# Key stacks written by ScalarE instead of by DMA, and second-choice adds moved to GpSimd, in a two-layer transformer kernel

## The diff under test

The tile kst and its DMAs are gone: in every iteration ACT writes kz itself, with four activations per half that multiply by a mask of the head's partitions. The first half of the keys of iteration n + 2 is still handled at step 34 of iteration n; the second half moves from step 40 to step 6 of iteration n + 1, and out of the group ahead of attention. The unit m of half 0 moves from step 42 to 41. The second add of each chunk of yback moves from DVE to POOL, in both layers.

```diff
-        kst = [at(f"kst{i}", Z + 159744 + 2048 * i, [CHUNK], F32R) for i in range(2)]
...
+                if u == 6 and nxt:
+                    units.append((u, ("k", 1)))
                 if u == 7 and n >= 1:
                     units.append((u, ("o", 1)))
...
-                if u == 40 and nxt2:
-                    units.append((u, ("k", 1)))
-                if u in (42, 44) and nxt:
+                if u in (41, 44) and nxt:
                     units.append((u, ("m", int(u == 44))))
...
-        FRONT = [(0, ("k", 0)), (0, ("k", 1)), (0, ("q", 0)), (0, ("q", 1))]
+        FRONT = [(0, ("k", 0)), (0, ("q", 0)), (0, ("q", 1))]
...
-            def key_stacks(n, turn):
-
-                if n < 0 or n + 2 >= NIT:
-                    return
-                for half in range(2):
-                    wait(sp, "ring_sca", upto(n, ("k", half)), PER_SCA, turn)
-                    if turn is not None:
-                        sp.sem_inc(sem("sync_waited"), 1)
-                    wait(sp, "b_full", NB * n + (32 if half == 0 else NB), NB, turn)
-                    if turn is not None:
-                        sp.sem_inc(sem("sync_waited"), 1)
-                    for j in range(HPG):
-                        r = slice(32 * j, 32 * j + 32)
-                        sp.dma_start(kz[n % 2][r, j, half * CHUNK:(half + 1) * CHUNK].bitcast(F32),
-                                     kst[half][r, :].bitcast(F32)).then_inc(sem(f"kz_in{half}"), 16)
-
-            attention_iterations(sp, key_stacks)
...
-        def both_choices_vector(v, l, c):
+        def first_choice_vector(v, l, c):
 
             v.wait_ge(sem(f"back_{c}"), 16 * (l + 1))
             tiles = slice(TPC * c, TPC * (c + 1))
             nc.vector.tensor_tensor(xres[:, tiles, :], xres[:, tiles, :], yback[l][:, tiles, 0, :],
                                     ALU.add).then_inc(sem(f"first_added{l}"), 1)
-            v.wait_ge(sem(f"first_added{l}"), c + 1)
-            nc.vector.tensor_tensor(xres[:, tiles, :], xres[:, tiles, :], yback[l][:, tiles, 1, :],
-                                    ALU.add).then_inc(sem(f"combined{l}"), 1)
...
-                if kind == "k" and n < 0:
+                if kind == "k":
+                    m = n + 2 if half == 0 else n + 1
+
+                    if m >= 2:
+                        wait(a, "b_full", NB * (m - 2) + (32 if half == 0 else NB), NB, turn)
                     for j in range(HPG):
-                        for c in range(2) if half == 1 or n == -1 else (slice(None),):
-                            c = slice(c * 256, c * 256 + 256) if c in (0, 1) else slice(0, CHUNK)
-                            to = slice(half * CHUNK + c.start, half * CHUNK + c.stop)
-                            last = nc.scalar.activation(kz[n % 2][:, j, to], psum[:, bank, c], ACT.Copy,
-                                                        scale=cst[:, C_HEAD + j:C_HEAD + j + 1])
-                elif kind == "k":
-                    if n >= 1:
-                        wait(a, f"kz_in{half}", 64 * n, 64, turn)
-                    last = nc.scalar.copy(kst[half][:], psum[:, bank, :])
+                        last = nc.scalar.activation(kz[m % 2][:, j, r], psum[:, bank, :], ACT.Copy,
+                                                    scale=cst[:, C_HEAD + j:C_HEAD + j + 1])
...
                     if (i, jt) == (0, 0):
-                        count = upto(m - 2, ("k", 1)) if m - 2 >= -1 else len(FRONT)
+                        count = upto(m - 2, ("q", 1)) if m - 2 >= -1 else len(FRONT)
                         wait(pe, "ring_sca", count, PER_SCA, turn)
-                        if m >= 2:
-                            wait(pe, "kz_in0", 64 * (m - 1), 64, turn)
-                    if (i, jt) == (TPB // 2, TPB // 2) and m >= 2:
-                        wait(pe, "kz_in1", 64 * (m - 1), 64, turn)
+                    if (i, jt) == (TPB // 2, TPB // 2):
+                        wait(pe, "ring_sca", upto(n, ("k", 1)), PER_SCA, turn)
...
+        def second_choices_gpsimd(g, l):
+
+            for c in range(NCH):
+                tiles = slice(TPC * c, TPC * (c + 1))
+                g.wait_ge(sem(f"first_added{l}"), c + 1)
+                nc.gpsimd.tensor_tensor(xres[:, tiles, :], xres[:, tiles, :], yback[l][:, tiles, 1, :],
+                                        ALU.add).then_inc(sem(f"combined{l}"), 1)
...
             mixture_gpsimd(g_)
+            second_choices_gpsimd(g_, 0)
             scatter_rows(g_, 1)
             pair_gpsimd(g_)
+            second_choices_gpsimd(g_, 1)
```

More of the change, by code:

```diff
@@ L929, in _, with first_choices @@
             v.wait_ge(sem("proj_added"), NCH)
-            def both_choices(c):
-                both_choices_vector(v, 0, 2 * c)
-                both_choices_vector(v, 0, 2 * c + 1)
+            def first_choices(c):
+                first_choice_vector(v, 0, 2 * c)
+                first_choice_vector(v, 0, 2 * c + 1)
             def combined_moments(c):
@@ L937, in combined_moments @@
                 moments(v, 1, c, done)
-            both_choices(0)
-            both_choices(1)
+            first_choices(0)
+            first_choices(1)
             combined_moments(0)
@@ L943, in _ @@
             nc.vector.tensor_tensor(gwl[:], gw_sb[:], gwh[:].bitcast(F32), ALU.subtract).then_inc(sem("gwl_ready"), 1)
-            both_choices(2)
+            first_choices(2)
             norm_vector(v, 1, 0, done)
             combined_moments(1)
-            both_choices(3)
+            first_choices(3)
             norm_vector(v, 1, 1, done)
@@ L990, in _ @@
             for c in range(NCH):
-                both_choices_vector(v, 1, c)
+                first_choice_vector(v, 1, c)
         def root_scalar(a, l, c):
@@ L1170, in body @@
                         _, width, skip = b_columns(g)
-                        bank = RING + (NB * n + u) % SCORES
+                        bank = 4 + (NB * n + u) % SCORES
                         nc.scalar.activation(pT[:, (g % 4) * HPG + j, 0:width], psum[:, bank, skip:skip + width],
@@ L1450, in ring_fill @@
                 elif w[0] == "k":
-                    wait(pe, "tok_ready", n + 3, 1, turn)
-                    src = tk[n % 2][:].rearrange("p x r -> p (x r)")
+                    m = n + 2 if half == 0 else n + 1
+                    wait(pe, "tok_ready", m + 1, 1, turn)
+                    src = tk[m % 2][:].rearrange("p x r -> p (x r)")
                 elif w[0] == "q":
@@ L1496, in body @@
                         q0, width, skip = b_columns(g)
-                        nc.tensor.matmul(psum[:, RING + (NB * n + u) % SCORES, 0:width + skip],
+                        nc.tensor.matmul(psum[:, 4 + (NB * n + u) % SCORES, 0:width + skip],
                                          kz[n % 2][:, j, jt * P:(jt + 1) * P],
```

## What the kernel has to compute

```python
# layer 0: x + attention(xn) + mixture(xn), x is (4, 1024, 128), 16 heads of 8, causal
scores = jnp.einsum('bhqd,bhkd->bhqk', q, k) / jnp.sqrt(8.)
attn = jax.nn.softmax(jnp.where(causal, scores, -jnp.inf), axis=-1)
ctx = jnp.einsum('bhqk,bhkd->bhqd', attn, v)
...
# both layers: 8 experts, the two best of each token; a token's two rows are added to x
logits = xt @ Wr
top_v, top_i = jax.lax.top_k(logits, 2)
out = sum over the two of  gate * expert(xt)
...
xn = _layernorm(x)
# layer 1: x + gated recurrence(xn) + mixture with 8 experts(xn)
```

## Baseline

| | |
|---|---|
| median of 3 runs | 1214.37 us (1214.23 to 1214.86) |
| profiled execution, its own time | 1214.37 us |
| its span | 1212.6 us |
| granted TensorE clock, mean | 0.94 |
| PE busy | 1040.3 us (86%) |
| DVE busy | 763.5 us (63%) |
| ACT busy | 711.6 us (59%) |
| POOL busy | 479.1 us (40%) |
| DMA kz<-kst | 112 issues, 64.0 KB each, 2.0 us to landing |
| DMA yback<-expert_rows | 16 issues, 512.0 KB each, 7.3 us to landing |

### Profiler output for the unedited kernel

The page is one execution under the profiler, slowest core; times in us unless marked ns, Lnnn a source line. Parts: engine busy times, 40 slices in busy tenths (PEclk is TensorE's granted clock), DMA queues, the critical chain, the costliest instruction groups (busy, mean ns, idle before and its releaser), DMA issues.

```text
span 1212.6 us, 25726 instructions
## 1 busy us (share of the span) xinstructions
PE 1040.3 (86%) x6717; PEld 741.8 (61%) x6718; DVE 763.5 (63%) x1888; ACT 711.6 (59%) x1651; POOL 479.1 (40%) x906
## 2 busy tenths in 40 slices
PE   4678799999999999999997899999935782699991
PEld 3534455555555555555543888888823562699991
DVE  7785467776767677767663655544558991365663
ACT  3536567677777776777675455555625450466660
POOL 2076773333332333333333033333310477356561
PEclk9888999999999999999998999999976897799996
DMA  9911110000000000000013211111151111455536
GB/s 232 199 43 35 50 54 10 17 11 17 17 17 17 17 9 15 11 17 17 18 70 106 70 48 45 44 46 44 34 188 44 55 52 54 110 146 139 137 108 210
DMA packets 76283, 77.99 MB, mean 64 GB/s; under 512 B 10220, under 2 KB 57080, under 8 KB 76214
## 3 DMA queue, kind: packets, MB, share of 16 engines
q1 hardware_dynamic: 66694, 59.74, 19.1%
q0 software_dynamic: 8864, 17.07, 4.2%
q10 hardware_dynamic: 656, 0.34, 0.1%
HBM read 40.55 MB, written 30.59 MB: 59 GB/s over the span
## 4 chain that ended last, share of the span: by engine, by line
PE 74%; POOL 9%; DVE 7%; issue 3%; ACT 3%; DMA 3%; SPq 0%; POOLq 0%; ACTq 0%; DVEq 0%
PE psum L1497 12%; PE psum L1439 12%; PE psum L1478 12%; POOL sorted_rows L1620 7%; PE psum L1381 6%; PE psum L1338 5%; PE psum L1461 4%; PE psum L1253 4%; PE psum L1255 3%; PE psum L1254 3%; PE psum L1327 3%; PE psum L1442 2%; DVE mpart L845 2%; PE psum L1365 2%; PE psum L1366 2%
## 5 line engine op out<-in xcount | busy, mean ns | idle before, releaser
L845 DVE TENSOR_REDUCE mpart<-psum 128x4 f32<-128x512 f32 x576 | 362.5, 684 | 161.4 <-PE psum L1442 83.9
L1172 ACT ACTIVATE pT<-psum 128x512 f32<-128x512 f32 (+3 forms) x768 | 341.3, 499 | 162.5 <-PE psum L1497 154.0
L1497 PE MATMUL psum<-qm,kz 128*128 128x512 f32 (+2 forms) x768 | 290.6, 405 | 5.9 <-ACT qm L1147 3.3
L1695 POOL TENSOR_SCALAR_AFFINE_SELECT pT<-pT 128x128 f32<-128x128 f32 x512 | 150.5, 305 | 331.4 <-ACT pT L1172 325.5
L1439 PE MATMUL psum<-kz,qs 128*128 128x512 f32 x576 | 237.5, 429 | 6.0 <-ACT qs L1143 4.0
L1497 PEld LDWEIGHTS psum<-qm,kz 128*128 128x128 f32 x768 | 140.6, 191 | 69.6 <-ACT pT L1172 49.3
L1478 PE MATMUL psum<-pT,Vs 128*32 128x512 f32 (+3 forms) x1536 | 164.4, 500 | 16.7 <-POOL pT L1695 16.6
L1439 PEld LDWEIGHTS psum<-kz,qs 128*128 128x128 f32 x576 | 109.0, 191 | 104.5 <-DVE mpart L845 81.0
L1620 POOL DMA_INDIRECT sorted_rows<-rows,slot_i x128 | 126.0, 984 | 101.0 <-DVE rows L667 64.8
L1633 POOL DMA_INDIRECT expert_rows<-yo,destf x71 | 68.9, 971 | 161.2 <-ACT yo L1040 157.5
L1643 POOL DMA_INDIRECT expert_rows<-pyo,destf x78 | 85.0, 1089 | 71.0 <-DVE pyo L767 55.2
(11 more groups left out here) (224 smaller groups left out, 1758.6 us busy)
## 6 DMA issues: line engine op xcount, KB each, us to landing
praw<-in_w SPq DMA_DIRECT2D x39, 256.0 KB
yback<-expert_rows SPq DMA_DIRECT2D x16, 512.0 KB, 7.3
kz<-kst SPq DMA_DIRECT2D x112, 64.0 KB, 2.0
sorted_rows<-pad_rows SPq DMA_DIRECT2D x1, 5148.0 KB, 43.7
px<-sorted_rows SPq DMA_DIRECT2D x39, 132.0 KB, 3.0
sorted_rows<-pad_rows SPq DMA_DIRECT2D x1, 4686.0 KB, 22.3
xg<-sorted_rows SPq DMA_DIRECT2D x71, 66.0 KB, 1.8
wst<-in_W SPq DMA_DIRECT2D x4, 1024.0 KB, 5.9
```

The costliest lines, as they stand in the source:

```text
L845: nc.vector.reduce_max(mpart[:, :, i, jt], psum[:, bank, :].rearrange("p (j k) -> p j k", j=HPG), AX).then_inc(sem("ring_vec"), 1)
L1172: nc.scalar.activation(pT[:, (g % 4) * HPG + j, 0:width], psum[:, bank, skip:skip + width], ACT.Exp, scale=HD ** -0.5).then_inc(sem("exp_d ...
L1497: nc.tensor.matmul(psum[:, RING + (NB * n + u) % SCORES, 0:width + skip], kz[n % 2][:, j, jt * P:(jt + 1) * P], qm[n % 2][:, q0 - skip:q0 ...
L1695: nc.gpsimd.affine_select(out=blk, in_=blk, compare_op=ALU.is_ge, fill=0.0, base=0, pattern=[[1, P]], channel_multiplier=-1).then_inc(sem( ...
```

## Timing with the edit

New time over old: 1.0095, so slower.

The changed kernel took 1224.76 us (median of four, 1223.9 to 1228.1) against 1214.3 us for the kernel before: a ratio of 1.0095, 95% interval 1.0076 to 1.0114. It is 10 us slower; the forecast was 1211 us with a range up to 1222 us. The span of the profiled execution went from 1212.6 to 1222.8 us, with the same mean granted clock (0.94).

The account below looks back on a forecast made before the run. Attention was taken to set most of the time, PE, ACT and DVE holding each other up; ACT bounds before it, DVE after the expert stages. Sum: -6 + 5 - 3.6 + 1.3 = -3.3 us, so 1211 us, range 1201 to 1222.

Parts of the forecast that it names:

- the term for the attention loop: Attention's 14 steady iterations: 3.4 us more ACT work each, mostly absorbed by idle time; 0.35 us lost each, 5 us in all.
- the gain that did not come in layer 0: After the first expert stage: eight adds of 0.69 us leave a DVE that is never idle, gaining 3.6 us.
- the adds at the end: End of the kernel: adds twice as long on POOL, eight outlasting the transfers they follow, cost 1.3 us.
- the start: Ahead of attention: eight half-width key copies leave ACT's first group and 3.04 us leaves the qm path; 6 us gained.
- Removing the DMAs gives nothing by itself: The DMAs that go: no profile row shows PE waiting for them, so no gain was counted.
- The way to the other side that the forecast named: Attention: bursts stop PE on three score banks, 1.2 us per iteration, 17 us in all, giving 1223 us; slower overall: 0.30.

## Review

### Why the prediction was wrong

The forecast was 1211 us, a gain of 3.3; the kernel became 10 us slower. Between the forecast of -3.3 us and the +10.2 us of the spans lie 13.5 us, of which the term for the attention loop makes 6.6, the gain that did not come in layer 0 about 3.5, the adds at the end 2.8 and the start 0.6. **The main cause is the late key half in the attention loop.** ScalarE there runs four activations of 128 x 512, 2.42 us in one piece, between the exponentials of steps 6 and 7. The exponential of step 7 starts 2.4 us late, its score bank stays full, PE stands still in front of the next score matmul, and the steady iterations grew from 34.65 to 35.60 us each: 11.6 us over attention. With three of the four activations of each key half cut to 8 columns (those heads then keep old keys, so only the time counts), and everything else left as in the change, the iteration was 34.7 us and the kernel took 1214.33 us, no different from the kernel before (ratio 0.9991 to 1.0012) and 10 us under the change. That run shortens both key halves; which of them costs is read from the times of the steps: after the late half the iteration is 1.0 us behind, and the early half adds 0.2. Each part of the change loses by itself: with the key stacks alone the kernel took 1220.5 us and with the adds alone 1218.94, where the kernel before took 1211.35 on the same chip.

Point by point:

- *The start gains 6 us.* Right. Full-width groups took 2.42 us (forecast 2.3), and the first exponential came 5.4 us earlier.
- *The steady iterations lose 0.35 us each, 5 us in all.* The mechanism was named rightly, bursts that hold up the exponentials and with them PE, but the term was mis-sized, and this is the step that failed most: 0.95 us an iteration, 11.6 us in all. The forecast set the late burst, 2.3 us of work, against 1.45 us of idle time and booked the rest as small. Step 12 was 1.0 us late. That this is near 2.42 - 1.45 = 0.97 is in part luck, for with a burst of 1.16 us, shorter than that idle time, step 12 was still 0.3 us late, and ACT sat idle for 0.62 us more. So the four full activations account for 0.7 us, about what a burst of 2.42 us exceeds those 1.16 + 0.62 = 1.78 us by. The burst at step 34 was sized about right: of its 1.84 us of extra work 0.2 us reached step 38, and the end of the iteration gave back 0.3.
- *PE's moved transposes were not in the sum.* They probably are the other 0.3 us at step 12: these stay whether the burst takes 1.16 or, with one activation in place of four, 0.69 us. The same 0.3 us come back from step 40 on, where the transposes stood before, so that the iteration with the short bursts was 34.70 us. Done twice, the transposes cost 0.4 us an iteration, by starting the burst later. No run has them at their old place with the new bursts, so the cause of the 0.3 us is argued.
- *Removing the DMAs gives nothing by itself.* Nothing measured speaks against it, and nothing isolates it: with two bursts of 1.16 us in place of two copies of 0.58, and no DMAs, the iteration was 34.70 us against 34.65.
- *In layer 0, eight adds off a saturated DVE gain 3.6 us.* This step failed. With the adds alone moved, the stretch from the first add to the first scatter took 55.2 us against 54.9. Adds of 5.5 us had left DVE, but it was busy for 49.1 us against 49.6: four operations on eight elements, 0.17 us each before, took 1.0 to 1.2 us, ending as POOL's adds did, and the adds that stayed took 1.1 us more in all.
- *At the end, 1.3 us are lost.* The direction was right, the size not: 4.1 us, both in the change and with the adds alone. The forecast took 1.45 us for each of eight POOL adds as running beside DVE's. Undisturbed they take 1.26 us, but they take turns with DVE's adds: 1.6 us each. GpSimd adding zeros on a scratch tile, nothing depending on it, stretched one of DVE's adds in each chunk but the first from 0.69 to 1.75 us and the last stage by 9.7 us, so the two engines do hold each other up without any shared data. The Trainium skill, "SBUF — State Buffer", section "SBUF: two separate sides", says that the port pair shared by the two engines is an exclusive lock, taken for the whole instruction, when a VectorE operation with two SBUF inputs meets a GpSimd operation that reads SBUF. The trace agrees: in that run one round of three adds took 2.39 us, where VectorE's two alone take 1.33 and all three, one after another, 0.69 + 0.69 + 1.26 = 2.64 us (the 0.25 us of overlap between 2.39 and 2.64 were not traced to a place), and in layer 0 of the changed kernel the batch-norm statistics, with one input, kept their 1.64 us beside POOL's adds. By that rule the adds could not be made parallel by moving them.

The whole: -5.4 at the start, +11.6 in attention, +4.1 at the end, and -0.1 in all between (each of the three stretches there within 1.5 us) make the 10.2 us of the spans. The way to the other side that the forecast named, PE stopped by the bursts at 1.2 us an iteration, was nearly what happened; it had been taken for the unlikely one. What stays open is why the stretch from the first add of layer 0 to the first scatter varies between 53.7 and 56.4 us among kernels whose adds there are alike or not; three kernels with all adds on DVE have 53.7, 54.9 and 56.2 us, and in them one wait of DVE for ScalarE's xh takes 0.9, 1.8 and 2.8 us.

### What to carry to other kernels

Idle time of an engine absorbs an inserted burst at most up to its own length, and in that very place: subtract (here 2.42 - 1.45 = 0.97 us, of which 0.7 us are the burst's by the runs), and charge the rest to each turn of the loop when nothing behind it has slack. Count what moves along with the burst, such as the transposes that feed it, as a term of its own: here 0.3 us at the new place and as much back at the old one. Cutting each burst in two, with the PSUM bank held until its last piece, made the iteration 35.9 us instead of 35.6. Adds with two SBUF inputs moved from VectorE to GpSimd ran here not beside VectorE's own two-input operations but in turn with them, and slowed even its tiny ones, so count them as added time and not as time moved away.

### What the runs showed of the hardware that was not expected

- Taking out three of four activations per key half made the loop slower: ACT stopped for 3.9 to 4.2 us at each turn of the loop, waiting for nothing that the profile names, and the instruction queue moved 60 packets in place of 35, five in each turn, three of them around the stop. With the same activations kept but narrowed to 8 columns, both were gone. So a loop with fewer instructions had code loaded again in every turn; in an experiment that removes work, shrinking instructions is safer than removing them. Why this loop body does it and the longer one not was not looked into.
- An add of GpSimd on data of its own lengthened a VectorE add from 0.69 to 1.75 us. In layer 0, GpSimd's adds to xres lengthened VectorE's operations of 128 x 8 elements on other tiles from 0.17 to 0.99 and 1.19 us, while a reciprocal of that size, with one SBUF input, kept its 0.19 us beside the same adds.
